# Last layer's top-2 experts: rows placed while the gate runs, results scattered home per tile

## The edit

The last layer gets functions of its own. Each expert has a region of 2048 rows in DRAM (`xregion`, 257 numbers a row: the row and the number of its home). During the gate, TensorE ranks each tile's choices with two small matmuls per tile, VectorE makes the slots of that tile, and GpSimd scatters it. A table of 39 row starts then says where each expert tile is loaded from, on GpSimd's queue. VectorE makes, from the home numbers in column 257, the addresses at which each result tile is scattered to `yback` by GpSimd. At the end SP loads `yback` in order, in 8 DMAs of 512 KB, VectorE adds them, and each quarter of x is written out by itself. The regions are zeroed in the third attention by 12 DMAs of 2048 rows each, issued by ScalarE. In layers 1 and 2 nothing of the arithmetic changes; `xs` and `ys` shrink from 42 to 26 tiles, with 16 zeroing DMAs of the first layer gone.

```diff
+def clear_act(kn, a, nth):
+    act, cleared = kn.nc.scalar, kn.sema("cleared", DMA)
+    parts = GATED_ROWS // REGION
+    to, lo = (kn.dram["xregion"], REGION * nth) if nth < parts else (kn.dram["yback"], REGION * (nth - parts))
+    if nth < CLEARED:
+        width = to.shape[1]
+        act.dma_start(to[lo:lo + REGION, :].rearrange("(p r) c -> p r c", p=P),
+                      a.zero[:, 0:width].rearrange("p (a c) -> p a c", a=1).to_broadcast([P, REGION // P, width])).then_inc(cleared.sem, DMA)
...
+REGION = N
+CHOICES = 2
+GATED_TILES = CHOICES * N // P + NE - 1
+GATED_ROWS = NE * REGION + CHOICES * N
+CLEARED = GATED_ROWS // REGION + CHOICES
...
+def gated_sp(kn, a):
...
+    for p in range(2):
+        sp.wait_ge(back[p].sem, back[p].at((a.M + 1 - p) // 2))
+    for b in range(B):
+        home = kn.sema(f"home{b}", DMA)
+        for k in range(CHOICES):
+            lo = k * N + b * T
+            sp.dma_start(a.back[:, k, b * TT:b * TT + TT, :],
+                         kn.dram["yback"][lo:lo + T, :].rearrange("(t p) d -> p t d", p=P)).then_inc(home.sem, DMA)
+    for b in range(B):
+        sp.wait_ge(added.sem, added.at(CHOICES * TT * (b + 1)))
+        sp.dma_start(a.out[b].rearrange("(t p) d -> p t d", p=P), kn.x[:, b * TT:b * TT + TT, :]).then_inc(out.sem, DMA)
+    sp.wait_ge(out.sem, out.at(B))
...
+def gated_pool(kn, a):
...
+    norm_pool(kn, "n")
+    for n in range(NT):
+        pool.wait_ge(xr_made.sem, xr_made.at(n + 1))
+        pool.tensor_copy(a.xr[:, n, 1, 0:D], a.xr[:, n, 0, 0:D]).then_inc(twin.sem, 1)
+    pool.wait_ge(xr_made.sem, xr_made.at(NT + 1))
+    pool.wait_ge(cleared.sem, cleared.at(CLEARED))
+    for n in range(NT):
+        pool.wait_ge(twin.sem, twin.at(n + 1))
+        pool.wait_ge(placed.sem, placed.at(n + 1))
+        for k in range(CHOICES):
+            pool.indirect_dma_start(
+                out=kn.dram["xregion"], out_offset=bass.IndirectOffsetOnAxis(ap=a.slot[:, n, k:k + 1], axis=0),
+                in_=a.xr[:, n, k, :], in_offset=None).then_inc(scatter.sem, DMA)
+    def weights(m):
+        e = gated_expert_of(pool, a, m)
+        if m:
+            pool.wait_ge(h_full.sem, h_full.at(NT + m - 1))
+        pool.dma_start(a.w1[:, m % 2, :, :],
+                       w["w1"][bass.ds(e, 1), :, :].rearrange("a (c p) f -> p (a c) f", p=P)).then_inc(wl[m % 2].sem, DMA)
+    def rows(m):
+        row = pool.value_load(a.tile_row[0:1, m:m + 1], min_val=0, max_val=GATED_ROWS - P)
+        if m >= 2:
+            pool.wait_ge(t_full.sem, t_full.at(m - 1))
+            pool.wait_ge(dest_made.sem, dest_made.at(m - 1))
+        pool.dma_start(a.xt[:, m % 2, :], kn.dram["xregion"][bass.ds(row, P), :]).then_inc(xl[m % 2].sem, DMA)
+    pool.wait_ge(routed.sem, routed.at(1))
+    for m in range(2):
+        weights(m)
+    pool.wait_ge(scatter.sem, scatter.at(CHOICES * NT))
+    for m in range(2):
+        rows(m)
+    def back_to(m):
+        pool.wait_ge(dest_made.sem, dest_made.at(m + 1))
+        pool.wait_ge(y_free.sem, y_free.at(NT + m + 1))
+        pool.indirect_dma_start(
+            out=kn.dram["yback"], out_offset=bass.IndirectOffsetOnAxis(ap=a.dest[:, m % 4, :], axis=0),
+            in_=a.y[:, m % 2, :], in_offset=None).then_inc(back[m % 2].sem, DMA)
+    for m in range(a.M):
+        if m + 2 < a.M:
+            rows(m + 2)
+            weights(m + 2)
+        if m:
+            back_to(m - 1)
+    back_to(a.M - 1)
...
+def gated_dve(kn, a):
...
+    def chosen(n):
+        p = n % 2
+        dve.wait_ge(y_free.sem, y_free.at(n + 1))
+        dve.tensor_copy(a.idle[:, 0:1], a.idle[:, 1:2])
+        kn.settle(dve, own, dve.max(a.best[:, p, :], a.y[:, p, :]))
+        dve.tensor_copy(a.idle[:, 0:1], a.idle[:, 1:2])
+        kn.settle(dve, own, dve.max_index(a.best_i[:, p, :], a.best[:, p, :], a.y[:, p, :]))
+        dve.tensor_copy(a.top[:, n, :], a.best[:, p, :])
+        kn.settle(dve, own, dve.tensor_copy(a.pick[:, n, :], a.best_i[:, p, 0:CHOICES]))
+        kn.settle(dve, own, dve.tensor_scalar(a.pick[:, n, :], a.pick[:, n, :], float(NE), None, ALU.min))
+        if n >= 2:
+            dve.wait_ge(rank_full.sem, rank_full.at(n - 1))
+        iota = cst["iota9"][:].rearrange("p (a e) -> p a e", a=1).to_broadcast([P, CHOICES, NE + 1])
+        kn.settle(dve, own, dve.tensor_tensor(a.oh[:, p, :, :], iota, over(a.pick[:, n, :], CHOICES), ALU.is_equal))
+        kn.settle(dve, own, dve.tensor_tensor(a.cum[:, p, 1, :], a.cum[:, p, 0, :], a.oh[:, p, 0, :], ALU.add))
+        to = a.cum[:, 1 - p, 0, :] if n + 1 < NT else a.last[:]
+        if n:
+            dve.wait_ge(rank_full.sem, rank_full.at(n))
+        dve.tensor_tensor(to, a.cum[:, p, 1, :], a.oh[:, p, 1, :], ALU.add).then_inc(oh_made.sem, 1)
+    def place(n):
+        p = n % 2
+        dve.wait_ge(rank_full.sem, rank_full.at(n + 1))
+        ranks = a.bank[p][:, 0:CHOICES * (NE + 1)].rearrange("p (k e) -> p k e", e=NE + 1)
+        kn.settle(dve, own, dve.tensor_tensor(a.at[:], ranks, a.oh[:, p, :, :], ALU.mult))
+        kn.settle(dve, own, dve.tensor_reduce(a.slot_f[:, n, :], a.at[:], AX.X, ALU.add))
+        dve.tensor_copy(a.slot[:, n, :], a.slot_f[:, n, :]).then_inc(placed.sem, 1)
+    hidden(0)
+    for n in range(NT):
+        if n + 1 < NT:
+            hidden(n + 1)
+        projected(n, a.b2[:, NE, :])
+        if n:
+            place(n - 1)
+        chosen(n)
+    place(NT - 1)
...
+    def numbered(m):
+        to, number = a.dest_f[:, m % 4, :], a.xt[:, m % 2, D:D + 1]
+        dve.wait_ge(xl[m % 2].sem, xl[m % 2].at(m // 2 + 1))
+        if m >= 4:
+            dve.wait_ge(back[m % 2].sem, back[m % 2].at(m // 2 - 1))
+        kn.settle(dve, own, dve.scalar_tensor_tensor(to, number, 0.0, a.trash[:, m:m + 1], ALU.is_equal, ALU.mult))
+        kn.settle(dve, own, dve.scalar_tensor_tensor(to, number, -1.0, to, ALU.add, ALU.add))
+        dve.tensor_copy(a.dest[:, m % 4, :], to).then_inc(dest_made.sem, 1)
+    for m in range(a.M + 1):
+        if m < a.M:
+            numbered(m)
+            hidden(NT + m)
+        if m:
+            e = gated_expert_of(dve, a, m - 1)
+            if m >= 3:
+                dve.wait_ge(back[(m - 1) % 2].sem, back[(m - 1) % 2].at((m - 1) // 2))
+            projected(NT + m - 1, a.b2[:, bass.ds(e, 1), :].rearrange("p a n -> p (a n)"))
+    q = 0
+    for b in range(B):
+        home = kn.sema(f"home{b}", DMA)
+        dve.wait_ge(home.sem, home.at(CHOICES))
+        for k in range(CHOICES):
+            for n in range(b * TT, b * TT + TT):
+                if q >= TT:
+                    dve.wait_ge(added.sem, added.at(q - TT + 1))
+                dve.scalar_tensor_tensor(x[:, n, :], a.back[:, k, n, :], a.wk[:, n, k:k + 1], x[:, n, :], ALU.mult,
+                                         ALU.add).then_inc(added.sem, 1)
...
+def gated_pe(kn, a):
...
+    def ranks(n):
+        p = n % 2
+        pe.wait_ge(oh_made.sem, oh_made.at(n + 1))
+        if n >= 2:
+            pe.wait_ge(placed.sem, placed.at(n - 1))
+        to = a.bank[p][:, 0:CHOICES * (NE + 1)]
+        pe.matmul(to, cst["tri"][:], a.oh[:, p, :, :].rearrange("p k e -> p (k e)"), start=True, stop=False)
+        pe.matmul(to, cst["ones"][:], a.cum[:, p, :, :].rearrange("p k e -> p (k e)"), start=False, stop=True).then_inc(rank_full.sem, 1)
+    for n in range(NT + 1):
+        if n < NT:
+            up(n, a.gw1, lambda c: kn.xnT[:, c, P * n:P * n + P])
+        if n:
+            down(n - 1, lambda f: a.gw2[:, f, :])
+        if n >= 2:
+            ranks(n - 2)
+    ranks(NT - 1)
+    pe.wait_ge(placed.sem, placed.at(NT - 1))
+    pe.matmul(a.bank[0][:, 32:32 + NE + 1], cst["ones"][:], a.last[:], start=True, stop=True).then_inc(rank_full.sem, 1)
+    pe.wait_ge(ld_w.sem, ld_w.at(NE))
+    pe.wait_ge(routed.sem, routed.at(1))
```

More of the change, by code:

```diff
@@ L687, in head_attention @@
         a.setup = setup
+        a.clears = ready and rope is None
+        if a.clears:
+            a.zero = sb("zero", [P, D + 1])
         a.wq = sb("wq", [P, DC, D])
@@ L753, in head_attention @@
             ends += ["maskrow", "live_made", "const"]
-        kn.fence(*((kn.sema(n).sem, kn.sema(n).base) for n in ends))
+        cleared = kn.sema("cleared", DMA)
+        kn.fence(*((kn.sema(n).sem, kn.sema(n).base) for n in ends), *(((cleared.sem, cleared.at(CLEARED)),) if a.clears else ()))
 class HeadBuffers:
@@ L1036, in head_pool @@
     pool.memset(a.vn[:, KT - 1, :, :, :], 0.0)
+    if a.clears:
+        pool.memset(a.zero[:], 0.0)
     pool.memset(a.nm[:], 0.0).then_inc(filled.sem, 1)
@@ L1332, in head_act @@
                 act.wait_ge(s_free.sem, s_free.at(last.s + 1))
+            if a.clears and u.b:
+                clear_act(kn, a, (u.b - 1) * NG + u.g)
             if u.b:
@@ L2040, in experts @@
         experts_act(kn, a)
[L2041 to L2045, removed]
+        for name, n in (("h_full", a.M), ("hT_made", a.M), ("y_full", a.M), ("y_free", a.M),
```

(123 more changed lines are left out.)

369 lines of the change are left out of this document (202 added, 167 removed).

## What the kernel has to compute

```python
xf = x.reshape(-1, 256)                                   # 2048 rows, after a layer norm
gate_logits = selu(xf @ gate_wi + gate_bi) @ gate_wo + gate_bo      # 256 -> 1024 -> 256
topv, topi = jax.lax.top_k(gate_logits, 2)
topv = topv / jnp.sum(topv, axis=-1, keepdims=True)
onehot = (topi[..., None] == jnp.arange(8))               # an index of 8 or more picks no expert
w = jnp.einsum('nk,nke->ne', topv, onehot)
h = selu(jnp.einsum('nh,ehf->enf', xf, exp_wi) + exp_bi[:, None, :])
out_e = jnp.einsum('enf,efh->enh', h, exp_wo) + exp_bo[:, None, :]
x = x + jnp.tanh(g_ffn[3]) * jnp.einsum('enh,ne->nh', out_e, w)
```

## The kernel as it stood

| what | value |
| --- | --- |
| time, median of 3 runs | 4068.46 us (4065.84 to 4070.88) |
| profiled execution, its own time | 4076.55 us |
| its span | 4075.3 us |
| PE busy in the span | 3524.0 us (86%) |
| DVE, ACT, POOL busy | 2211.7, 2055.9, 609.8 us |
| DMA xt<-xs on SP's queue, 128 KB, median from issue to landing | 2.3 us |
| DMA ys<-y on SP's queue, 128 KB | 1.7 us |
| DMA w<-in_L_w on POOL's queue, 1024 KB | 5.4 us |
| DMA out_x<-x on SP's queue, 2048 KB | 7.5 us |

### Its profile

The page is one execution under the profiler, slowest core; times in us unless marked ns, Lnnn a source line. Parts: engine busy times, 40 slices in busy tenths (PEclk is TensorE's granted clock), DMA queues, the critical chain, the costliest instruction groups (busy, mean ns, idle before and its releaser), DMA issues. The chain is left out here.

```text
span 4075.3 us, 53447 instructions
## 1 busy us (share of the span) xinstructions
PE 3524.0 (86%) x19306; PEld 1893.8 (46%) x19306; DVE 2211.7 (54%) x3483; ACT 2055.9 (50%) x4506; POOL 609.8 (15%) x621
## 2 busy tenths in 40 slices
PE   5899999988589999998798699999988979884993
PEld 2334343335323333333696133333337856674992
DVE  6766667737477776773304577777731133451332
ACT  2566766652236666765233266766652322343661
POOL 2111111001143522001202101010002100003003
PEclk7999999999879999999799699999998989997996
DMA  8132323025554422203764612221026420304555
GB/s 185 48 83 64 82 64 88 11 79 174 166 153 92 114 65 65 50 1 102 214 232 151 194 41 65 49 65 33 17 72 246 157 72 33 116 1 147 183 183 95
DMA packets 262303, 412.69 MB, mean 101 GB/s; under 512 B 46251, under 2 KB 191091, under 8 KB 259867
## 3 DMA queue, kind: packets, MB, share of 16 engines
q1 hardware_dynamic: 220422, 283.60, 25.5%
q0 software_dynamic: 27360, 98.58, 7.9%
q10 hardware_dynamic: 14261, 27.10, 2.0%
HBM read 287.52 MB, written 127.07 MB: 102 GB/s over the span
## 5 line engine op out<-in xcount | busy, mean ns | idle before, releaser
L1106 DVE TENSOR_REDUCE mxp<-m 128x1 f32<-128x802 f32 x1536 | 1445.9, 987 | 475.7 <-PE m L1219 473.6
L1342 ACT ACTIVATE e_t<-s 128x512 f32<-128x512 f32 (+1 forms) x2496 | 1357.0, 599 | 679.6 <-PE s L1241 678.5
L1219 PE MATMUL m<-kaug,qaug 97*128 97x401 bf16 x3072 | 807.8, 345 | 110.7 <-DMA qaug<-qready 46.4
L1241 PE MATMUL s<-qaug,kaug 100*128 100x512 bf16 (+1 forms) x2496 | 861.2, 384 | 14.7 <-ACT e_t L1342 11.8
L1255 PE MATMUL pv<-e_t,v 128*32 128x512 f32 (+1 forms) x4992 | 668.3, 607 | 0.2
L1241 PEld LDWEIGHTS s<-qaug,kaug 100*128 100x128 bf16 (+1 forms) x2496 | 235.0, 100 | 684.5 <-ACT e_t L1342 484.0
L1219 PEld LDWEIGHTS m<-kaug,qaug 97*128 97x128 bf16 x3072 | 273.7, 99 | 510.7 <-DVE mxp L1106 224.7
L2378 PE MATMUL y<-w,hT 128*128 (+1 forms) x1504 | 343.3, 382 | 11.6 <-DVE hT L2214 11.6
L2378 PEld LDWEIGHTS y<-w,hT 128*128 128x128 f32 x1504 | 280.9, 192 | 47.7 <-issue 6.4
L2369 PE MATMUL h<-xtT,w 128*128 128x128 f32 x2496 | 296.9, 278 | 2.1 <-DMA w<-in_L_w 1.6
L2369 PEld LDWEIGHTS h<-xtT,w 128*128 128x128 f32 x2496 | 290.3, 195 | 3.5 <-issue 1.8
(11 more groups left out here) (305 smaller groups left out, 3293.3 us busy)
## 6 DMA issues: line engine op xcount, KB each, us to landing
w<-in_L_w POOLq DMA_DIRECT2D x78, 1024.0 KB, 5.4
w<-in_L_w SPq DMA_DIRECT2D x24, 1024.0 KB
kaug<-kparts SPq DMA_DIRECT2D x16, 1200.8 KB
kaug<-kready SPq DMA_DIRECT2D x32, 600.4 KB
kaug<-kready SPq DMA_DIRECT2D x16, 1200.8 KB
kready<-p_ks SPq DMA_DIRECT2D x36, 384.0 KB, 5.9
p_ctx<-in_ctxT SPq DMA_DIRECT2D x24, 512.0 KB
values<-p_vb ACTq DMA_DIRECT2D x24, 512.0 KB
```

The costliest lines, as they stand in the source:

```text
L1106: dve.tensor_reduce(a.mxp[:, u.g % 2, half, n:n + 1], a.m_slot[u.m % 2][:].rearrange("p (a n) -> p a n", a=2)[:, :, 0:PIECE + 1], AX.XY, A ...
L1219: m = pe.matmul(slot[:, 512 * k:512 * k + PIECE + 1], a.qaug[0:R_MAX, u.g, j, P * qc:P * qc + P], a.kaug[0:R_MAX, u.g, j, k0:k0 + PIECE + ...
L1241: pe.matmul(slot[0:KW[u.k], :], a.kaug[0:R_ALL, u.g, u.j, P * u.k:P * u.k + KW[u.k]], a.qaug[0:R_ALL, u.g, u.j, :], start=True, stop=True) ...
L1342: act.activation(a.e_t[0:KW[u.k], e % 2, u.j, :], a.s_slot[u.s % 3][0:KW[u.k], :], ACT.Exp).then_inc(s_free.sem, 1)
```

## Measured

New time over old: 0.9839, so faster.

The changed kernel takes 4002.51 us (median of 4 runs, 4002.06 to 4006.44) against 4069.53 us for the kernel before (4 runs, 4065.84 to 4070.88): ratio 0.9839, 95% interval 0.9822 to 0.9856, that is 67 us less. The profiled execution has a span of 4001.5 us.

A forecast was written before the change was run, and what follows sets the result against it. It took TensorE as the limit in gate and experts and idle in the two stretches after them. From 4068.5 us, minus 38 and 35, plus 6, 20 and 3, it reached 4024 us, range 3994 to 4050.

The forecast's parts named there:

- the gap: Between the gate's last result and first expert transpose: ranking and scatters move under the gate, 61.6 us becomes some 24, saving 38.
- the tail: After the last expert result: one scatter, ordered loads beside additions and a quarter store, 65.1 us becomes some 30, saving 35.
- the expert stage: 39 expert tiles: row loads wait behind result scatters on GpSimd's queue, costing 1 us per two tiles, 20 us.
- the clears: Third attention: 12 zero writes of 2.1 MB each, forecast to cost about 3 us.
- two weight loads of 5.4 us: Before the first expert transpose: two weight loads of 5.4 us land ahead of the first rows, within some 24 us left.
- gathers paced by their descriptors: End of the old kernel: descriptors set the pace of its 32 gathers, before the store, in a stretch of 65.1 us.
- The gate: 16 gate tiles: TensorE already always busy, so two small matmuls a tile add about 0.4 us each tile, 6 us.
- the room that the forecast gave it: VectorE during the gate: busy 9.59 of 20 us, so it has room for placing the choices.
- the overrun: Expert tiles: rows arriving later than TensorE wants them, put at 1 us per two tiles, 20 us over 39 tiles.
- the forecast's own terms: Expert tiles: result 6.7, scatter 1.3, load issue 1 and landing 2.3 make 11.3 us; TensorE wants rows after about 11.

## Afterwards

### Why the prediction was right, and which steps missed

The forecast was 4024 us with a range of 3994 to 4050; the time was 4002.5. The direction and its two sources were right. Of the 21.5 us of error, 18.4 are two gains put too low (the gap by 2.9, the tail by 5.9) and two costs put too high (the expert stage by 6.6, the clears by 3); the rest lies with what the forecast had no term for, ahead of the last part.

The main cause: 32 scatters and 32 gathers, which GpSimd issues one by one in about 1.25 us each, stood alone on the path before and after the experts. Taking them off shortened the gap by 40.9 us and the tail by 40.9 us. Putting the scatters back behind the gate alone lengthened the gap again by 35.5 us (4045.9 us); putting gathers back in the tail alone lengthened it by 28.6 us (4027.5 us). In the kernel before the gathers were slower still, one in 1.66 us, since nearly all of them read one row.

- The gap between the gate's last result and the first expert transpose: forecast to shrink by 38 us to about 24, it shrank by 40.9 to 20.3. The table was ready 9.1 us after the last result (forecast about 10), and the first transpose came 11.1 us later. The forecast had two weight loads of 5.4 us ahead of the rows; from the issue of the first of them to the arrival of the rows it took 9.8 us in all, less than the two would take one after the other (10.8).
- The tail, from the last expert result to the end: forecast -35 us with some 30 left, it was -40.9 with 24.2 left. What missed is the size of the remainder. Additions that took 0.48 us one by one ran at 0.40 us each without waits between them (32 in 12.8 us), and the loads ran ahead of them, so that only the 5.3 us up to the first addition were seen. Writing x out in four parts was worth 4.8 us: with one store of 2 MB in their place the tail took 29.0 us.
- The reason given for the old tail, gathers paced by their descriptors, was only part of it. Gathers of different rows, put into the changed kernel's tail, are indeed paced by GpSimd's issue: one in 1.25 us or a little more, each landed 2.8 us later. But the gathers of the kernel before waited for the DMA engines: one landed in 1.66 us, the last took 11.8 us, and the share of the engines was 0.94. With all indices set to one row the same picture came back (one in 1.75 us, 11.1 us to land, share 0.92) and the tail grew from 52.9 to 67.3 us. The gate has 256 outputs and there are eight experts; the reference's top-2 picks an expert in 184 of 4096 choices, and the old kernel sent every other choice to slot 0. So almost all its gathers read one row.
- What the 40.9 us of the tail are made of: 4.8 for the single store, 28.6 for gathers in place of loads, and 7.5 that are left by subtraction. The 7.5 understate the one row, as the old tail saved time elsewhere: its first gather went out 2.0 us after the last result (3.4 with gathers put into the changed kernel), and only 0.5 us of additions followed the last gather (3.3 there). From the first gather's issue to the last one's landing it took 55.1 us in the kernel before and 43.2 us with gathers in order. The one row was thus worth about 12 us of the old tail, by an estimate from these two; no run gave the old kernel other indices.
- The gate: forecast +6, measured +5.9; the time per tile went from 7.03 to 7.48 us, with two ranking matmuls a tile added. It stayed 7.48 with the scatters moved out of the gate, so they run free under it. VectorE had the room that the forecast gave it: 13.24 of 20 us busy. That the +5.9 is so close is in part luck. The 0.45 us were put at 0.4, and 16 of them are 7.2 us; the profiled execution got 1.5 us back at the gate's last tile, whose 16 matmuls ran at a granted clock of 1.00 in 3.72 us, where the kernel before had 0.71 and 5.17 us. In five of the seven profiles with this gate they took 5.41 us, and the gate cost 7.6 us or more.
- The expert stage: forecast +20 us by rows that come late behind the scatter of a result, measured +13.4. The mechanism was right and the size was off: the overrun was put at 1 us for two tiles, where the forecast's own terms, 11.3 us against about 11, give 0.3 us. TensorE's wait at those transposes was 8.4 us in all over 17 of them, 0.5 us each. A third buffer for the rows, with each load issued a tile earlier, took 12.6 us off the stage (3995.6 us) and left it at 294.6, against 293.7 in the kernel before, so this was the loss to within 1 us. The issue order on the one queue made it, not the traffic: the load of 128 KB itself took 2.4 us at the median, as against 2.3 on SP's queue before. The Trainium skill, page "DMA: Bandwidth & Descriptors", section "Issuing engine by pattern", gives simple loads and stores to Sync and indirect ones to GPSIMD. The trace shows a price of doing otherwise, since the plain row load stood behind an indirect DMA of 1.0 us and its wait for a result; no run here put the changed kernel's row loads on SP's queue.
- The 12 writes of zeros in the third attention: forecast +3 us, and nothing was seen. TensorE is busy 661.25 us of 700 with them and 661.11 without, and ScalarE issues one in 0.56 us.
- About 4 us of the gain lie ahead of the last part. Its start lies up to 15 us apart in profiles of the same code, so no cause is named for them.

### What to carry to other kernels

Count the indirect DMAs that stand in a row with the other engines idle, at about 1.25 us each on GpSimd: put the scatters under the stage that makes their indices, and have each result scattered home as it comes, so that the last step is a plain load. When a DMA moves to a queue that also carries another stream, look at what that stream waits for; a third buffer gave the stage back nearly all that the shared order took. And don't send unused indices to one row: give them rows of their own.

### What the runs showed of the hardware

Gathers of 128 rows of 1 KB from DRAM landed in 2.8 us at the median whether the rows lay in order or in eight interleaved stretches (DMA share 0.30 to 0.53 in windows). From one single row they landed in 11.1 us, with a share of 0.92 and 14.4 us more for the 32. Why that is so wasn't tried.

GpSimd issued an indirect DMA of 128 rows in 0.95 us with 0.30 us between two, for scatters and gathers alike, also when the DMA engines were busy to 0.92.

After a wait of 2.5 us for its operand TensorE ran the same 16 matmuls in 3.72 us in two profiles of the changed gate (granted clock 1.00) and in 5.41 us in five (granted clock 0.68 on average with three row buffers, so part of that time at the lower level, 1.2 GHz). What decides between the two isn't shown.

Twelve writes of 2 MB each from a broadcast zero tile, issued by ScalarE, doubled the DMA share of an attention from 0.16 to 0.31 and left its time as it was.
